# GpSimd takes over splits and layer norms, and three stretches of a transformer block are reordered

**Trace summary.** The page is one execution under the profiler, slowest core; times in us unless marked ns, Lnnn a source line. Parts: engine busy times, 40 slices in busy tenths (PEclk is TensorE's granted clock), DMA queues, the critical chain, the costliest instruction groups (busy, mean ns, idle before and its releaser), DMA issues.

```text
span 199.2 us, 3057 instructions
## 1 busy us (share of the span) xinstructions
PE 185.5 (93%) x1014; PEld 129.0 (65%) x1014; DVE 155.5 (78%) x370; ACT 113.8 (57%) x201; POOL 62.7 (31%) x91
## 2 busy tenths in 40 slices
PE   7869799989899998989999999999999998989994
PEld 2335448844343897879447898898988446874393
DVE  2798987998949989999545999475867996778943
ACT  2348688748598504459365362347965786666500
POOL 3815446262056330740441110545005910031000
DMA  5999780000000000000000000000000000002003
GB/s 159 303 241 194 244 337 3 2 0 3 0 0 0 2 5 0 0 0 0 3 0 0 0 0 3 2 0 2 3 0 0 0 0 0 3 18 89 0 3 105
DMA packets 4351, 8.59 MB, mean 43 GB/s; under 512 B 496, under 2 KB 2672, under 8 KB 4080
## 3 DMA queue, kind: packets, MB, share of 16 engines
q1 hardware_dynamic: 3328, 6.16, 8.6%
q0 software_dynamic: 720, 2.16, 5.7%
q10 hardware_dynamic: 288, 0.08, 0.2%
HBM read 9.51 MB, written 1.05 MB: 53 GB/s over the span
## 4 chain that ended last, share of the span: by engine, by line
PE 53%; DVE 27%; issue 10%; ACT 6%; DMA 2%; POOL 0%; DVEq 0%
PE bank L1295 12%; PE bank L1368 11%; PE bank L1308 8%; PE bank L1425 7%; PE bank L1353 4%; PE bank L1379 4%; DVE mixed L901 3%; PE bank L1262 3%; PE bank L1339 2%; DVE stats L808 2%; DVE inner L901 2%; PE bank L1391 2%; DMA X<-in_x 2%; DVE mixed L916 2%; ACT sig_bf L601 1%
## 5 line engine op out<-in xcount | busy, mean ns | idle before, releaser
L1308 PE MATMUL bank<-actT_bf,expert_gu 128*128 128x512 bf16 x176 | 42.8, 380 | 3.5 <-DVE e_inv L909 1.5
L601 ACT ACTIVATE sig_bf<-bank 128x512 bf16<-128x512 f32 x44 | 26.0, 596 | 12.0 <-PE bank L1308 8.5
L1308 PEld LDWEIGHTS bank<-actT_bf,expert_gu 128*128 128x128 bf16 x176 | 15.5, 98 | 26.5 <-DVE inner L901 4.5
L370 POOL TENSOR_TENSOR rstd<-var_eps,minus_half 128x2 f32<-128x2 f32 x16 | 12.4, 773 | 28.2 <-DVE var_eps L825 26.4
L1425 PE MATMUL bank<-val_hi,silu_hi 128*128 128x256 f32 x64 | 18.5, 289 | 0.5 <-DVE silu_lo L1029 0.5
L1425 PE MATMUL bank<-val_lo,silu_hi 128*128 128x256 f32 x64 | 18.1, 283 | 0.0
L1425 PE MATMUL bank<-val_hi,silu_lo 128*128 128x256 f32 x64 | 18.1, 283 | 0.0
L901 DVE TENSOR_TENSOR inner<-sig_bf,bank 128x512 bf16<-128x512 bf16 x22 | 14.8, 682 | 3.2 <-ACT sig_bf L601 3.2
L901 DVE TENSOR_TENSOR mixed<-sig_bf,bank 128x512 bf16<-128x512 bf16 x22 | 14.8, 682 | 1.9 <-ACT sig_bf L601 1.8
L1020 DVE TENSOR_TENSOR inner<-inner,bank 128x512 f32<-128x512 f32 x16 | 10.3, 682 | 6.0 <-ACT inner L667 6.0
L667 ACT ACTIVATE inner<-bank 128x512 f32<-128x512 f32 x16 | 9.0, 598 | 10.2 <-PE bank L1295 8.6
(11 more groups left out here) (129 smaller groups left out, 434.2 us busy)
## 6 DMA issues: line engine op xcount, KB each, us to landing
expert_gu<-in_expert_gu POOLq DMA_DIRECT2D x3, 384.0 KB, 7.2
X<-in_key SPq DMA_DIRECT2D x1, 1024.0 KB, 5.1
val_stage<-in_val SPq DMA_DIRECT2D x1, 1024.0 KB, 7.6
result<-X SPq DMA_DIRECT2D x3, 256.0 KB, 2.2
expert_down<-in_expert_down POOLq DMA_DIRECT2D x1, 704.0 KB, 10.1
X<-in_x SPq DMA_DIRECT2D x2, 256.0 KB, 3.5
X<-in_x SPq DMA_DIRECT2D x1, 512.0 KB, 8.1
kv_w<-in_rkv SPq DMA_DIRECT2D x1, 512.0 KB, 5.9
```

Source lines behind the costliest of these rows:

```text
L370: g.tensor_tensor(rstd[:, q, 0, tiles], var_eps[:, q, 0, tiles], minus_half[:, tiles], ALU.pow).then_inc(rstd_ready, 1)
L601: a(sig_bf[:, n % 2, :], ring_bank(n, 0)[:, :], ACT.Sigmoid).then_inc(act_read_ring, 1)
L1308: last = mm(ring_bank(n, side)[:, :], expert_gu[:, c, side, k, :], actT_bf[:, j % 2, k, :], start=(k == 0), stop=(k == KH - 1))
```

**Timings so far.**

- median of three runs: 200.89 us (200.86 to 201.22)
- the profiled execution's own time: 200.97 us
- its span, first to last instruction: 199.2 us
- TensorE matmul busy: 185.5 us (93%)
- VectorE busy: 155.5 us (78%)
- ScalarE busy: 113.8 us (57%)
- GpSimd busy: 62.7 us (31%)
- chain that ended last: PE 53%, DVE 27%, issue 10%, ACT 6%
- mean granted TensorE clock: 1.000 of full speed

**Computes.**

```python
x = x + 0.5 * ffn(layernorm(x))          # passes 0 (batch 0) and 1 (batch 1)
x = x + rwkv_block(layernorm(x))
x = x + 0.5 * ffn(layernorm(x))          # passes 2 and 3

def ffn(x):                              # expert matmuls in bf16, the shared ones and the router in float32
    g, u = x @ shared_gate.T, x @ shared_up.T
    shared = sigmoid(g) * u @ shared_down.T
    w = softmax(x @ router.T)            # the two largest are kept: comb
    he = sigmoid(x @ w_gate[e].T) * (x @ w_up[e].T)
    return x + shared + sum(comb[e] * (he @ w_down[e].T))

def rwkv_block(x):
    h = ln1(x); hh = time_shift(h)
    k, v, r = (mix(h, hh) @ W.T for W in (Wk, Wv, Wr))
    x = x + sigmoid(r) * wkv(k, v) @ Wo.T
    h = ln2(x); hh = time_shift(h)
    return x + sigmoid(mix(h, hh) @ Wcr.T) * (silu(mix(h, hh) @ Wkey.T) @ Wval.T)
```

**Change tried.** In the first pass the third expert chunk goes ahead of the first shared product, and the split of the shared weights' low part (`shared_gu_lo`) moves from VectorE to GpSimd, ahead of two of its weight loads. The four normalisations of batch 1's first layer norm (`q = 1`), two on VectorE and two on ScalarE before, move to GpSimd (`norm_all`). VectorE's router chain is spread between expert chunks, its constants go to the start, and the statistics of batch 1 are taken in two halves; `comb` is spread one chunk later. The load of the key weights waits for the last group of gate and up weights and no longer for the down weights. On GpSimd `split_shared(1, 1)` goes behind the six mixed tiles, and `add_x1(0)` behind batch 1's `rwkv`. Around batch 0's output projection the last expert chunk of pass 1 goes behind the projection, and both parts of `rwkv` go ahead of chunk 8. The diff, with one line of context; the two entries of the ring `experts(0, 0, 3)` and `experts(0, 3, 5)` are the same move as on the engines:

```diff
 NO_HISTORY = -1e38
-ACT_NORMS = {1: (1, 3), 2: (1, 3), 6: (1, 3), 7: (1, 3)}
+POOL_NORM = 1
+ACT_NORMS = {2: (1, 3), 6: (1, 3), 7: (1, 3)}
 FILL = 6
...
-    return (experts(0, 0, 2) + shared(0, 0) + experts(0, 2, 5) + shared(0, 1) + experts(0, 5, 10) + shared(1, 0)
+    return (experts(0, 0, 3) + shared(0, 0) + experts(0, 3, 5) + shared(0, 1) + experts(0, 5, 10) + shared(1, 0)
             + experts(0, 10, EC) + shared(1, 1)
...
-    return T * q + t + 1 - act_normed(q, t)
+    return T * q + t + 1 - act_normed(q, t) - (T if q > POOL_NORM else 0)
...
         act_normed_ready = sem("act_normed_ready")
+        pool_normed_ready = sem("pool_normed_ready")
         half_residual_ready = sem("half_residual_ready")
...
                          rkv_d[:, 1:3].rearrange("p w k m -> p (w k m)")).then_inc(kv_loaded, 16)
-            sp.wait_ge(down_loaded, 16)
+            sp.wait_ge(gu_loaded[3], 16)
             sp.dma_start(key_stage, key_d).then_inc(key_loaded, 16)
...
                                     ALU.pow).then_inc(rstd_ready, 1)
-                    if q:
+                    if q > POOL_NORM:
                         residual_scalars(q, h)
-                if q == 0:
+                if q == POOL_NORM:
+                    norm_all(q)
+                if q <= POOL_NORM:
                     for h in halves:
...
                                     ALU.pow).then_inc(inner_rstd_ready, 1)
+
+            def norm_all(q):
+
+                b = BLOCK_OF_LN[q]
+                for t in range(T):
+                    pool.wait_ge(rstd_ready, 2 * q + t // 2 + 1)
+                    g.tensor_scalar(normed[:, b, t, :], X[:, b, t, :], mv[:, q, t, 0:1], rstd[:, q, 0, t:t + 1],
+                                    ALU.subtract, ALU.mult).then_inc(pool_normed_ready, 1)
...
             load_gate_up(2)
+            pool.wait_ge(shared_hi_ready, 1)
+            g.tensor_tensor(shared_gu_lo[:].rearrange("p s k m -> p (s k m)"), shared_gu,
+                            shared_gu_hi[:].rearrange("p s k m -> p (s k m)").bitcast(f32),
+                            ALU.subtract).then_inc(shared_lo_ready, 1)
             load_gate_up(3)
             g.dma_start(expert_down[:, :, :], expert_down_d).then_inc(down_loaded, 16)
-            inv_std(1)
+            inv_std(POOL_NORM)
             pool.wait_ge(comb_ready, 1)
...
             split_shared(1, 0)
-            split_shared(1, 1)
             pool.wait_ge(comb_ready, 2)
...
             pool.wait_ge(mixed_ready, 3 * KH)
+            split_shared(1, 1)
             split_value_weights(0)
...
             split_key_weights(3)
-            add_x1(0)
             inv_std(4)
...
             r_over_b(1)
+            pool.wait_ge(rwkv_ready, 2 * KH)
+            add_x1(0)
             inv_std(5)
...
                     q = LN_OF_PASS[j]
-                    act.wait_ge(normed_ready, dve_normed(q, t))
+                    if q == POOL_NORM:
+                        act.wait_ge(pool_normed_ready, t + 1)
+                    else:
+                        act.wait_ge(normed_ready, dve_normed(q, t))
                     if q in ACT_NORMS:
...
             copy_first()
-            experts(0, 0, 2)
+            experts(0, 0, 3)
             act.wait_ge(shared_down_loaded, 16)
...
             shared(0, 0)
-            experts(0, 2, 4)
+            expert(0, 3)
             exp_logits(0)
...
             expert(0, 4)
-            norm_tile(1, X, 1)
             shared(0, 1)
-            norm_tile(1, X, 3)
             expert(0, 5)
...
             copy_bf(1, 0)
+            expert(0, 9)
             copy_comb(0)
-            expert(0, 9)
             copy_bf(1, 1)
...
             norm(0, X)
+            dve.wait_ge(ident_loaded, 16)
+            v.tensor_copy(ident_bf[:, :], ident[:, :]).then_inc(consts_ready, 1)
+            dve.wait_ge(vec_loaded, 16)
+            v.tensor_scalar(first_rel[:, :], vec[:, FIRST, :], -NO_HISTORY, None, ALU.add).then_inc(consts_ready, 1)
             dve.wait_ge(transposed, KH)
...
             v.tensor_copy(shared_gu_hi[:].rearrange("p s k m -> p (s k m)"), shared_gu).then_inc(shared_hi_ready, 1)
-            dve.wait_ge(shared_hi_ready, 1)
-            v.tensor_tensor(shared_gu_lo[:].rearrange("p s k m -> p (s k m)"), shared_gu,
-                            shared_gu_hi[:].rearrange("p s k m -> p (s k m)").bitcast(f32),
-                            ALU.subtract).then_inc(shared_lo_ready, 1)
-            split_actT(0)
-            experts(0, 0, 2)
+            split_actT(0, [0])
+            expert(0, 0)
+            split_actT(0, [1])
+            expert(0, 1)
             dve.wait_ge(x1_loaded, 16)
-            take_stats(1, X)
-            for h in range(2):
-                finish_half(1, h)
+            take_stats(1, X, (0, 1))
+            finish_half(1, 0)
+            expert(0, 2)
+            take_stats(1, X, (2, 3))
+            finish_half(1, 1)
             shared(0, 0)
-            expert(0, 2)
+            expert(0, 3)
             shift_logits(0)
-            expert(0, 3)
-            norm(1, X)
             combine_weights(0, 0, 4)
             expert(0, 4)
-            dve.wait_ge(ident_loaded, 16)
-            v.tensor_copy(ident_bf[:, :], ident[:, :]).then_inc(consts_ready, 1)
-            combine_weights(0, 4, PARTS)
-            dve.wait_ge(vec_loaded, 16)
-            v.tensor_scalar(first_rel[:, :], vec[:, FIRST, :], -NO_HISTORY, None, ALU.add).then_inc(consts_ready, 1)
+            combine_weights(0, 4, 6)
             shared(0, 1)
             expert(0, 5)
+            combine_weights(0, 6, 8)
             expert(0, 6)
...
             expert(0, 7)
+            combine_weights(0, 8, PARTS)
             split_actT(1, [1])
...
             wkv_part(0, [1])
-            rwkv_part(0, [0])
-            expert(1, 8)
-            rwkv_part(0, [1])
-            experts(1, 9, EC)
+            rwkv_part(0)
+            experts(1, 8, 10)
             times_comb(1, 5, 8)
...
             add_time_mix(0, 1)
+            expert(1, 10)
             times_comb(1, 8, EC)
...
                     for t in range(T):
-                        if k == 0:
+                        if k == 0 and q == POOL_NORM:
+                            pe.wait_ge(pool_normed_ready, t + 1)
+                        elif k == 0:
                             pe.wait_ge(normed_ready, dve_normed(q, t))
...
             transpose_ln(0)
-            experts(0, 0, 2)
+            experts(0, 0, 3)
             pe.wait_ge(shared_lo_ready, 1)
             shared(0, 0)
-            expert(0, 2)
+            expert(0, 3)
             transpose_logits(0)
-            experts(0, 3, 5)
+            expert(0, 4)
             shared(0, 1)
...
             transpose_ln(1)
-            experts(0, 7, 9)
+            experts(0, 7, 10)
             pe.wait_ge(consts_ready, 4)
             spread_comb(0)
-            expert(0, 9)
             shared(1, 0)
...
             rkv(2, 0)
-            experts(1, 8, EC)
+            experts(1, 8, 10)
             project_out(0)
+            expert(1, 10)
             down_shared(1)
```

**Predicted.** It took the first pass as bound by several engines in turn, with holes on TensorE; 1.2 + 1.0 + 0.7 - 0.8 + 0.5 + 0.1 = 2.7 us, from 200.89 to 198.2 us, range 196.6 to 199.7 us.

**After the run.** Run time went down by 1.1%.

The changed kernel takes 198.81 us (median of four runs, 198.59 to 198.98), the kernel before 200.91 us in the runs beside it. The ratio is 0.9892, with a 95% interval of 0.9875 to 0.9909: 2.1 us faster.

What follows compares the result with a forecast made beforehand.

Steps and rivals of the forecast that it cites:

- The two holes on TensorE: First pass: filling holes of 1.66 us before the first shared product and 1.26 us at VectorE's router chain gains 1.2 + 1.0 us.
- The later `comb`: With new GpSimd work overlapping short VectorE operations, later `comb` holds up GpSimd's shared splits and ScalarE: a 0.8 us loss.
- A small product of batch 1's router chain on VectorE: End of pass 0: took 0.97 us during a GpSimd subtraction; moving `split_shared(1, 1)` behind the mixing gains about 0.7 us.
- The sum of 128 x 1024 on GpSimd: Channel mixing: `add_x1(0)` holds a two-column VectorE operation 2.25 us, TensorE idles only 0.51 us; moving it gains about 0.5 us.
- The new order around batch 0's output projection: Batch 0's output projection: TensorE has work all through, so the reordering gains only 0.1 us.
- The forecast's rival: GpSimd's split before two weight loads, with later `comb`, holds TensorE back some 3 us: 201.6 us; chance of slower 0.07.

**Why the prediction was right, and which of its sizes were off.**

The kernel became 2.1 us faster (200.91 to 198.81 us), where 2.7 us (198.2 us) had been forecast. The main cause is the reordering of the first pass: with all of it put back and the two later parts kept, the kernel took 200.38 us, 1.6 us more than the changed one. Inside the first pass two things carry it. With the router's chain of short VectorE operations put back in one piece ahead of a shared product, the kernel took 199.79 us, 1.0 us more; with the low split back on VectorE and the third expert chunk back behind the first shared product, 199.56 us, 0.75 us more. With the four norms back on VectorE and ScalarE it took 199.19 us, 0.4 us more, which is near the noise. The three make 2.1 us and not 1.6 us, since each was undone with the others in place. Two smaller moves of the first pass were not undone alone: the later place of `split_shared(1, 1)` and the earlier load of the key weights.

Point by point, with what the traces of before and after show. The times are in us from the start of VectorE's first statistics, when the first input has landed:

- The two holes on TensorE, forecast at 1.2 + 1.0 us. Right as a pair: the transposes of batch 1 came 1.98 us earlier (19.73 to 17.75 us). The first was mis-sized: undone alone, the split and chunk cost 0.75 us. With them undone the second part of batch 0's shared product, `shared(0, 1)`, started on TensorE 1.08 us later (17.72 - 4.12 against 16.36 - 3.84 us), near the forecast, but VectorE's product of it only 0.24 us later (20.94 - 4.12 against 20.42 - 3.84 us), and the transposes 0.54 us: VectorE was the next limit. The second measured 1.0 us when undone alone.
- The later `comb` (the router's weights, spread for the products' scaling) and the new GpSimd work, forecast as a loss of 0.8 us because GpSimd's shared splits and ScalarE would be held up. A loss of near that size was there, 0.61 us, ahead of batch 1's shared product, where TensorE waited 0.81 us instead of 0.31 us, but not by that mechanism: the chain that ended last runs through VectorE, which now makes `comb` (24.34 us, 0.68 us) between two expert products, and through no GpSimd or ScalarE operation that waits for `comb`. With the router chain back in one piece that wait was 0.32 us, so the later place of the chain brings it. GpSimd's new norms show no cost: with them taken away nothing was won. That the size came out near is in part luck.
- A small product of batch 1's router chain on VectorE, held by a GpSimd subtraction at the end of pass 0, forecast to give back 0.7 us. This is the step that failed most. The operation did shrink from 0.97 to 0.19 us, but between batch 1's shared product and the time mixing the lead grew by only 0.25 us (1.37 to 1.62 us), and no run ties even these to the moved split alone. TensorE was close behind all along: counted from the start of each trace, it ran without a hole from 28.0 to 43.5 us before and from 26.4 to 41.8 us after, and VectorE, earlier now, waited 0.36 us for the down projection. The prediction took the whole length of a short chain on VectorE as the gain and did not ask how far behind it TensorE was.
- The sum of 128 x 1024 on GpSimd moved behind batch 1's `rwkv`, forecast to gain 0.5 us. Measured 0.76 us between the traces and 0.7 us between the medians when it alone was put back (199.52 us). The mechanism was right and the size read too low from the row: the hole is given as 0.51 us, but from the start of the last matmul ahead of it to the start of the next went 0.91 us, where it is 0.23 us without a hole, so the start alone was 0.68 us late. All 0.76 us stand at batch 1's transposes, some 3 us behind the hole (86.45 to 84.33 us, a lead of 2.12 us after 1.36 us). In its new place, at 104.94 us, the sum costs nothing that shows: from there to the end the lead changes by 0.05 us.
- The new order around batch 0's output projection, forecast to gain 0.1 us. The sign was wrong between the traces: 0.26 us were lost, since TensorE now waits 0.55 us for both `rwkv` products. The kernel with only the old first pass, against the kernel before, shows the same wait (0.56 us) and a loss of 0.27 us. But with the old order alone put back into the changed kernel it took 199.02 us, no gain: there TensorE waits in the down projection instead, behind a gap of 0.28 us on VectorE that no trace explains. So the new order costs some 0.27 us in one setting and nothing in the other.

The traces' terms make 1.98 - 0.61 + 0.25 - 0.26 + 0.76 + 0.05 = 2.17 us, against 2.1 us in the medians. The forecast's rival, that GpSimd's split ahead of two weight loads would hold TensorE up, did not come true. The last gate and up weights had landed by 16.7 us, when the key load that waits for them was issued, 3.5 us earlier than before (20.16 us).

The VectorE operations that took 2.25 and 0.97 us started while a GpSimd sum or subtraction ran and ended as it ended, within 0.1 us (84.22 against 84.20 us, 37.08 against 37.03 us from the start of the trace). The Trainium skill, SBUF — State Buffer, section "SBUF: two separate sides", says that the port pair shared by the two engines is an exclusive lock held for a whole instruction. The trace agrees for these two.

**What to carry to other kernels.**

A hole on one engine is worth its length only until the next place where another engine is the limit (1.08 us on TensorE became 0.54 us at the transposes here). Nor is the idle time in a row the whole delay: the hole given as 0.51 us was worth 0.76 us. So add up leads from landmark to landmark, by the starts of the same matmul, not from rows. A chain of short operations can be spread over the gaps of its engine, but its last part then stands ahead of later work of that engine, and gives back part (0.6 of 1.6 us here). A long GpSimd operation with two inputs belongs where VectorE has nothing short and urgent to do: moving one was worth 0.7 us with no work taken away.

**What the runs showed that was not expected.**

- GpSimd's normalisation of a 128 x 256 float32 tile took 1.23 us (four took 4.87 us), about as long as its subtraction of 128 x 512 (1.27 us) and three times VectorE's (two took 0.73 us).
- During these norms (15.86 to 20.73 us) a VectorE product of two small tiles, at 17.90 us, took 0.20 us, as when it ran alone (0.19 us at 34.57 us), and so did another one at 19.90 us. While GpSimd did a subtraction of two tensors the first product took 0.97 us. So not every GpSimd operation held VectorE up. The Trainium skill, SBUF — State Buffer, section "SBUF: two separate sides", has a VectorE operation with two inputs in that memory blocked by a GpSimd operation that reads it; this run does not agree, and the measurement decides here.
- The first input's landing scattered over 0.5 us between the profiled executions (first statistics at 3.79 to 4.30 us), as much as several of the effects looked for.
